# Loading the second token tile from ScalarE's DMA queue instead of SyncE's

**Profile.** One profiled execution on the slowest core, in us unless ns is written; L12 is line 12 of the kernel. 1 busy time (PEld: TensorE's weight loads), 2 busy tenths in 40 slices (PEclk: granted clock), 3 DMA queues, 4 the chain that ended last, 5 costly groups with the idle time before them and its releaser, 6 DMA issues.

```text
span 72.8 us, 1198 instructions; the slowest of 8 cores (71.9 to 72.8 us)
## 1 busy us (share of the span) xinstructions
PE 67.9 (93%) x435; PEld 58.7 (81%) x435; DVE 55.7 (77%) x104; ACT 36.5 (50%) x68; POOL 7.8 (11%) x17
## 2 busy tenths in 40 slices
PE   4966999999999999999999999999999999999950
PEld 1302899999998999898999999898888888888940
DVE  0049979759776999999989597699899997378730
ACT  6200895575649797795959192835603800304000
POOL 4006005700000000000000000000000000803600
PEclk9999999999999999999999999999999999999999
DMA  0799979999999999999999840000000000000052
GB/s 2 175 283 291 278 265 337 356 313 306 328 351 361 307 293 374 359 328 331 348 322 263 239 135 2 0 0 0 0 9 0 0 0 0 0 0 0 1 215 72
DMA packets 5189, 13.18 MB, mean 181 GB/s; under 512 B 576, under 2 KB 832, under 8 KB 5056
## 3 DMA queue, kind: packets, MB, share of 16 engines
q1 hardware_dynamic: 5184, 13.11, 57.0%
HBM read 12.59 MB, written 0.52 MB: 180 GB/s over the span
## 4 chain that ended last, share of the span: by engine, by line
PE 87%; DMA 5%; DVE 4%; issue 0%
PE gu_bank L436 39%; PE sum_bank L414 32%; PE gu_bank L547 8%; DMA X<-x 5%; PE sum_bank L455 2%; PE turn_bank L421 2%; PE gu_bank L455 2%; DVE bn L589 2%; PE gu_bank L421 1%; DVE out_sb L758 1%; DVE mean_var L591 1%; DVE xhat L712 0%; PE gu_bank L429 0%; DVE var_eps L593 0%; PE turn_bank L491 0%
## 5 line engine op out<-in xcount | busy, mean ns | idle before, releaser
L436 PE MATMUL gu_bank<-xT_hi,gu_w 128*128 128x256 f32 x160 | 23.4, 280 | 0.0
L436 PEld LDWEIGHTS gu_bank<-xT_hi,gu_w 128*128 128x128 f32 x160 | 21.2, 188 | 0.6
L414 PE MATMUL sum_bank<-down_w,hT 128*128 128x512 f32 x60 | 15.4, 392 | 0.0
L436 PE MATMUL gu_bank<-xT_lo,gu_w 128*128 128x256 f32 x80 | 12.6, 279 | 0.0
L623 DVE TENSOR_TENSOR gu_w<-gu_raw,gu_w 128x1024 fp32r<-128x1024 f32 x9 | 11.0, 1222 | 1.8 <-ACT gu_w L322 1.8
L414 PEld LDWEIGHTS sum_bank<-down_w,hT 128*128 128x128 f32 x60 | 10.7, 188 | 1.9
L436 PEld LDWEIGHTS gu_bank<-xT_lo,gu_w 128*128 128x128 f32 x80 | 10.7, 188 | 0.0
L414 PE MATMUL sum_bank<-fuse_w,rT 128*128 128x512 f32 x42 | 10.1, 392 | 0.0
L322 ACT ACTIVATE gu_w<-gu_raw 128x1024 fp32r<-128x1024 f32 x9 | 9.4, 1047 | 0.0
L414 PEld LDWEIGHTS sum_bank<-fuse_w,rT 128*128 128x128 f32 x42 | 7.8, 188 | 1.6
L303 ACT ACTIVATE xT_hi<-turn_bank 128x256 fp32r<-128x256 f32 (+1 forms) x4 | 2.0, 492 | 13.1 <-PE turn_bank L421 13.1
(11 more groups left out here) (70 smaller groups left out, 76.2 us busy)
## 6 DMA issues: line engine op xcount, KB each, us to landing
gu_raw<-pairs SPq DMA_DIRECT2D x11, 512.0 KB, 12.1
third_raw<-thirds SPq DMA_DIRECT2D x11, 256.0 KB, 10.6
gu_raw<-first SPq DMA_DIRECT2D x4, 256.0 KB, 5.7
q_val<-q_w SPq DMA_DIRECT2D x1, 1024.0 KB, 10.6
gu_raw<-branch SPq DMA_DIRECT2D x1, 515.5 KB, 8.2
X<-x SPq DMA_DIRECT2D x2, 256.0 KB, 4.1
q_zero<-q_zeros SPq DMA_DIRECT2D x1, 256.0 KB, 11.4
q_scale<-q_scales SPq DMA_DIRECT2D x1, 256.0 KB, 12.7
```

The costliest lines, as they stand in the source:

```text
L414: mm = pe.matmul(ps, a, b, start=(first and j == 0), stop=(last and j == len(pairs) - 1))
L436: mm = pe.matmul(gu_bank[s % GU_BANKS][:, half * T:(half + 1) * T], gu_w[:, s % GU_SLOTS, part, col:col + P], xT[:, k, :], start=(first an ...
```

**Old kernel.**

| what | us |
|---|---|
| median of 3 runs | 74.61 |
| the profiled execution | 74.56 |
| its span (slowest core, core 1) | 72.8 |
| spans of the 8 cores | 71.9 to 72.8 |
| TensorE busy, matmuls | 67.9 (93%) |
| VectorE busy | 55.7 (77%) |
| ScalarE busy | 36.5 (50%) |
| DMA transfer of X in the chain that ended last | 3.77 (5%) |

**Reference program.**

```python
x = x + attn(layernorm(x))      # 6 powers of a gated branch, and a SiLU feed-forward
x = x + linear(layernorm(x))    # 512x512 weights, 5-bit values with a scale and a zero per 32

def attn(y):
    approx_up = y @ up_w.T
    delta = y @ gate_w.T - local_point
    out = approx_up @ local_approx_output.T
    for m in 1..6:
        d = |delta|**m / m!      # signed for odd m
        t = d * approx_up        # zeroed where |delta| > 2.5, for m > 4
        out += t @ fuse_weight[:, :, m - 1].T
    return out + (silu(y @ ffn_gate_w.T) * (y @ ffn_up_w.T)) @ ffn_down_w.T   # F = 1248
```

**Patch.** The loop over two tiles on SyncE becomes one load, that of tile 0. The load of tile 1 becomes the first instruction of ScalarE's program, ahead of the Silu on one column. Both still signal the same semaphores.

```diff
@@ sync engine
-            for i in range(TILES):
-                sp.dma_start(X[:, i, :], x[i * P:(i + 1) * P, :]).then_inc(x_loaded[i], 16)
+            sp.dma_start(X[:, 0, :], x[0:P, :]).then_inc(x_loaded[0], 16)
             for i in range(2):
                 sp.dma_start(gu_raw[:, i, 0:H], first[2 * i, :, :]).then_inc(half_loaded[i], 16)
                 sp.dma_start(gu_raw[:, i, H:GUW], first[2 * i + 1, :, :]).then_inc(gu_loaded[i], 16)
@@ scalar engine
+            act.dma_start(X[:, 1, :], x[P:2 * P, :]).then_inc(x_loaded[1], 16)
             act.wait_ge(warm_set, 1)
             act.activation(silu_gate[:, 0, 0:1], warm[:, 0:1], ACT.Silu).then_inc(silu_set, 1)
             split_turned(0, 0)
```

**Effect.** Change in run time: +3.9%.

The kernel after takes 77.38 us (median of 5 runs, 77.28 to 77.67) against 74.61 us for the kernel before. The second figure and the ratio leave out slow executions, for the kernel before those of 77.92 and 81.56 us. The ratio is 1.039, with a 95% interval of 1.0365 to 1.0423: slower by about 2.8 us. The profiled execution took 77.38 us. Its slowest core, with a span of 75.6 us, is typical: in the other four executions the slowest spans are 75.5 to 75.9 us.

A forecast was written before the change was run, and what follows sets the result against it. The start was taken as bound by a chain through VectorE. Tile 0 later, tile 1 earlier and nothing from the weights summed to 0 to 0.3 us slower, about 74.7 us, range 74.1 to 75.4.

The forecast's parts named there:

- What bounds the start: First 7 us: a chain through VectorE, tile 0's landing, two statistics, then scaling; changes there should reach the end unchanged.
- the price of sharing for tile 0: Start: tile 0 shares the DMA engines with tile 1 from its start and lands 0.3 us later (0 to 0.6).
- Tile 1 0.2 to 0.5 us earlier: Start: tile 1, issued about 0.43 us earlier, lands 0.2 to 0.5 us earlier, which wins little.
- The weights: Start: all weights also start about 0.43 us earlier but win nothing, as ScalarE's first split did not wait for them.
- The way to a slower end: Start: tile 0 lands only with tile 1, 1.3 us later; 76.3 us or more; chance 0.06 for slower by over 2%.
- The clock: Start, within the slower case: TensorE, waiting for tile 0 with filler done, loses some full clock; no separate size given.

**Why the prediction was wrong.**

The main cause of the 2.8 us is that the loads were issued too close together on two queues, so that tile 0, for which everything waits, came late. On the slowest core it was complete at 6.41 us instead of 4.50. The wait then cost TensorE its clock for a while, another 0.94 us. That it is a matter of time and not of the queue is shown by the run in which tile 1 kept ScalarE's queue but was issued 0.3 us after tile 0, with the weights about as late as before: 74.54 us, the time of the kernel before (ratio 1.001).

How the 1.91 us come about is shown only in part. On two queues tile 0 loses its place ahead of tile 1: the two landed 0.2 us apart. But the worst delay falls on one core of each neighbouring pair, the one that moved nothing before 2.2 us. These four cores had tile 0 at 5.9 to 6.7 us, the other four at 4.0 to 5.0.

- **What bounds the start** was right. As predicted, the chain runs through the landing of tile 0, two statistics in VectorE's order and the scaling; 2.47 us from landing to scaled half tile before, 2.46 after. What was lost there reached the end undiminished: the last 60.8 us are the same.
- **The step that failed is the price of sharing for tile 0**, put at "0.3 us later (0 to 0.6)". It was 1.91 us between the slowest cores. The prediction took the 570 KB that had been moved by 4.50 us to be both tiles, so that they seemed to share the DMA engines already. The bytes could not show that. With no weight under way and both tiles on one queue, about 500 KB had been moved on core 2 (177 GB/s for 2.83 us) when tile 0 was complete, and still tile 0 landed before 3.75 us on every core, 0.6 to 0.9 us ahead of tile 1. With the tiles issued together on two queues, again with no weights, VectorE started on tile 0 at 4.0 to 4.35 us on four cores and 4.85 to 5.45 on the other four. In the changed kernel VectorE started on it at 4.0 to 4.2 us on three cores and 5.0 to 6.8 on five.
- **"Tile 1 0.2 to 0.5 us earlier"** was wrong as well. It was issued 0.44 us earlier and landed about 1 us later on the slowest core: 0.72 + 5.9 = 6.6 us, where it had landed at 1.16 + 4.4 = 5.6.
- **The weights** were looked at only for what an earlier issue wins ("nothing", rightly, since ScalarE did not wait for them). What they take was left out. With tile 1 issued 0.3 us after tile 0 but the weights as early as in the change, tile 0 was early on all cores, yet tile 1 landed as late as 6.35 us, and the kernel took 76.62 us. Holding the weights back by 0.4 us more is the only difference to the run of 74.54 us.
- **Neither part is the cause alone.** With the weights held until 1.57 us and the tiles still issued together, the kernel took 76.09 us. The two losses do not add up: 1.55 and 2.1 us by themselves, 2.8 together.
- **The way to a slower end was named rightly**: tile 0 lands with tile 1 and TensorE loses part of its full clock, 76.3 us or more. Its condition came true, with 1.91 us where it had 1.3, and it was held for unlikely. It should have been the main case: nothing in the rows showed what would keep tile 0 ahead once the two tiles stood in different queues.
- **The clock** was in that rival without a price of its own: 74.6 and 1.3 us leave about 0.4 us for it in the 76.3. It cost 0.94. TensorE was idle for 2.33 us for want of tile 0; then the granted clock was 0.50 of its upper level, 1.2 instead of 2.4 GHz, from 8.1 to 11.5 us. With 20 instead of 7 filler products at the start (TensorE multiplies a tile of ones while there are no tokens) it was not seen to fall on the slowest core, and the stretch from the scaled half tile to the large products, which had taken 5.93 us, took 4.97. The whole kernel still took 77.01 us: tile 0 came at 7.58 us on that core, and on the seven others the added products themselves stood in the chain.

The Trainium skill, page "DMA: Bandwidth & Descriptors", section "Queues, rings and completion order", says that each DMA engine takes turns between the queues that have work for it. The trace agrees: on core 0 the two tiles of the changed kernel landed 0.2 us apart (5.7 and 5.9 us after their issue), where on one queue they had been about a microsecond apart (landings at 4.50 and about 5.56 on core 1 of the kernel before). The same page, section "Issuing engines are not separate DMA queues", says that issuing from several engines "will only save the time on the sequencer it takes to initiate the DMA". Here that was 0.44 us for tile 1; the runs show that it can also cost, 2.8 us in this kernel.

What stays open is why one core of each pair is worse. With only the tiles under way, four cores moved nothing before 2.2 us while each one's neighbour was moving 42 to 59 GB/s. The late start is not the whole of it: with tile 1 issued 0.3 us after tile 0 and the weights held, two cores also moved nothing before 2.2 us, and their tile 0 was complete at 3.75 and 4.09 us. The Trainium skill, page "HBM Reference", section "Specifications (TRN2)", says that the two cores of a pair share the bandwidth of one memory, about 716 GB/s; by that figure the pair was far from its limit then, so bandwidth alone does not explain the late start. What the pair shares in starting transfers was not isolated.

**What to carry to other kernels.**

A queue is also an order. Before a load is moved to another engine's queue to save its issue time, ask which loads stood behind it and will now run beside it: the load that everything waits for should be alone in front, and 0.4 us of earlier issue for the others cost 2 us here. Where two queues are wanted, try to start the second a little later and to hold the bulk behind it; in this kernel 0.3 us for the second tile and 0.8 us for the weights, counted from tile 0, were enough.

**What the runs showed of the hardware that was not expected.**

- With two loads of 256 KB issued in one moment on two queues, one core of each neighbouring pair started to move data only after 2.2 us, the other before; the tile that all wait for was then usable at 4.85 to 5.45 us instead of 4.00 to 4.35, and at 3.49 to 3.73 us with one queue.
- Steps of 0.3 to 0.4 us in the issue of a load moved the end of the kernel by 1.55 and 2.1 us, about five times the step itself.
